# Attention block: which engine copies the turned probabilities and gathers the new keys' columns, and how its waits are ordered

### What is the reference?

```python
x = x + _L0_cond_ref(...)            # attention, 512 cached keys + 32 new ones
# in it, for each sequence b and head h (D = 128):
q = _rope(_rmsnorm(x @ Wq.T)); k = _rope(_rmsnorm(x @ Wk.T)); v = x @ Wv.T
k_all = concat([k_cache[block_table], k]); v_all = concat([v_cache[block_table], v])
scores = einsum('bqhd,bkhd->bhqk', q, k_all) * SCALE
scores = where(valid, scores, -1e30) # cached keys at or past cache_seqlens are masked
probs = softmax(scores)
o = einsum('bhqk,bkhd->bqhd', probs, v_all)   # then o @ Wo.T
x = x + lora1(x); x = x + lora2(x); x = x + lora3(x)
```

### Which lines change?

- All eight copies of turned probabilities of a sequence are ScalarE's, and so are the two copies of the turned new columns (`new_turned_out`).
- VectorE gathers the new keys' columns (`gather_new`) instead of GpSimd, just before it inverts the sums.
- `mask_scores` waits on the mask once for each sequence and then only on `qk_done`; its waits on `probs_ready`, `probs_turned` and `new_gathered` are gone. `nmax` has four columns instead of two.
- The order of the waits in `exponentials`, `turned_out`, `new_turned_out`, `normalize` and `turn_probs` is changed.

```diff
-        BY_VECTOR = HK - 1
...
-        nmax = sb("nmax", [P, 2])
+        nmax = sb("nmax", [P, RING])
...  GpSimd
-            def gather_new(b, half):
-
-                first = HALF_HEADS * half
-                wait_all(pool, pool_passed, (probs_ready, HK * b + HALF_HEADS * (half + 1)),
-                         (new_turned, HALVES * b + half - 1))
-                pool.tensor_copy(probs_new[:, half, :, :], probs[:, first:first + HALF_HEADS, CACHED:KEYS])\
-                    .then_inc(new_gathered, 1)
...
                 make_mask(par, seqlen_now[:, par:par + 1])
-                gather_new(pool.snap(b - 1), 0)
                 wait_all(pool, pool_passed, (mask_ready, b + 1), (pv_done, HK * (b - 1)))
                 fetch_values(par, vrow_now[:, par, :])
-                gather_new(pool.snap(b - 1), 1)
...  ScalarE
             def exponentials(i, n):
-                u, par = PAIR * i + n, n % 2
-                act.wait_ge(scores_masked, u + 1)
+                u = PAIR * i + n
                 if n % HALF_HEADS == 0:
                     wait(act, rsum_ready, (PAIR // HALF_HEADS) * i + n // HALF_HEADS - 1)
-                act.activation(probs[:, n % SLOTS, :], probs[:, n % SLOTS, :], ACT.Exp, bias=nmax[:, par:par + 1],
+                act.wait_ge(scores_masked, u + 1)
+                act.activation(probs[:, n % SLOTS, :], probs[:, n % SLOTS, :], ACT.Exp, bias=nmax[:, n % RING:n % RING + 1],
                                scale=-1.0, accum_out=sums[:, n % SLOTS:n % SLOTS + 1]).then_inc(probs_ready, 1)
 
             def turned_out(i, n):
                 u, par = PAIR * i + n, n % 2
+                wait(act, pv_done, u - 1)
                 act.wait_ge(probs_turned, u + 1)
-                wait(act, pv_done, u - 1)
-                if n % HK == (BY_VECTOR + 1) % HK:
-                    wait(act, probsT_ready, u)
                 act.copy(probsT[:, par, :, :].rearrange("k j q -> k (j q)"), ps[:, turn_bank(n), :])\
                    .then_inc(probsT_ready, 1)
 
+            def new_turned_out(i, n):
+
+                group, g_par = (PAIR // HALF_HEADS) * i + n // HALF_HEADS, (n // HALF_HEADS) % 2
+                wait(act, seq_done, 2 * i + n // HK)
+                act.wait_ge(new_turned, group + 1)
+                act.copy(probsT_new[:, g_par, :], ps[:, NEW_BANK, 0:P]).then_inc(probsT_new_ready, 1)
+
             def step(i, n):
-                if there(i, n - 5) and (n - 5) % HK != BY_VECTOR:
+                if (n - 6) % HALF_HEADS == HALF_HEADS - 1 and there(i, n - 6):
+                    new_turned_out(i, n - 6)
+                if there(i, n - 5):
                     turned_out(i, n - 5)
...  VectorE
             def mask_scores(i, n):
-                u, par = PAIR * i + n, n % 2
-
-                wait_all(dve, dve_passed, (qk_done, u + 1), (mask_ready, 2 * i + n // HK + 1),
-                         (probs_ready, u - 1), (probs_turned, u - SLOTS + 1),
-                         (new_gathered, (PAIR // HALF_HEADS) * i + n // HALF_HEADS - 1))
+                u = PAIR * i + n
+                if n % HK == 0:
+                    dve.wait_ge(mask_ready, 2 * i + n // HK + 1)
+                wait_all(dve, dve_passed, (qk_done, u + 1))
...
-            def invert_sums(i, n):
+            def gather_new(i, n):
 
                 u, first = PAIR * i + n, (n - HALF_HEADS + 1) % SLOTS
+                group, g_par = (PAIR // HALF_HEADS) * i + n // HALF_HEADS, (n // HALF_HEADS) % 2
                 dve.wait_ge(probs_ready, u + 1)
-                dve.reciprocal(rsum[:, (n // HK) % 2, (n // HALF_HEADS) % 2, :], sums[:, first:first + HALF_HEADS])\
-                   .then_inc(rsum_ready, 1)
-
-            def turned_out(i, n):
...
-            def new_turned_out(i, n):
...
+                wait(dve, new_turned, group - 1)
+                dve.tensor_copy(probs_new[:, g_par, :, :], probs[:, first:first + HALF_HEADS, CACHED:KEYS])\
+                   .then_inc(new_gathered, 1)
+
+                dve.reciprocal(rsum[:, (n // HK) % 2, g_par, :], sums[:, first:first + HALF_HEADS]).then_inc(rsum_ready, 1)
 
             def normalize(i, n, side):
 
                 b, places = 2 * i + n // HK, slice(2 * side, 2 * side + 2)
-                dve.wait_ge(seq_done, b + 1)
                 dve.wait_ge(rsum_ready, HALVES * (b + 1))
                 wait(dve, oT_ready, HALVES * b)
+                dve.wait_ge(seq_done, b + 1)
...  TensorE
             def turn_probs(i, n):
                 u = PAIR * i + n
-                pe.wait_ge(probs_ready, u + 1)
                 wait(pe, probsT_ready, u - 1)
                 if turn_bank(n) == NEW_BANK:
                     wait(pe, probsT_new_ready, (PAIR // HALF_HEADS) * i + n // HALF_HEADS)
+                pe.wait_ge(probs_ready, u + 1)
```

More of the change, by code:

```diff
@@ L769, in make_mask, with gather @@
                     .then_inc(mask_ready, 1)
-            def gather_new(b, half):
-                first = HALF_HEADS * half
-                wait_all(pool, pool_passed, (probs_ready, HK * b + HALF_HEADS * (half + 1)),
-                         (new_turned, HALVES * b + half - 1))
-                pool.tensor_copy(probs_new[:, half, :, :], probs[:, first:first + HALF_HEADS, CACHED:KEYS])\
-                    .then_inc(new_gathered, 1)
-            def prepare(i, par):
+            def gather(i, par):
                 b = pool.snap(2 * i + par)
@@ L796, in _ @@
             make_mask(1, seqlen[:, 1:2])
-            gather_new(0, 0)
             fetch_values(1, vrow[:, GATHERS:2 * GATHERS])
-            gather_new(0, 1)
             with pool.Fori(1, BATCH // 2) as i:
                 for par in range(2):
-                    prepare(i, par)
-            for half in range(HALVES):
-                gather_new(BATCH - 1, half)
+                    gather(i, par)
         @block.scalar
@@ L839, in step @@
                     split_high(i, n)
-            over_units(act, step, 5)
+            over_units(act, step, 6)
         @block.vector
@@ L867, in mask_scores @@
                                          mask[:, (n // HK) % 2, :].rearrange("q (a k) -> q a k", a=2),
-                                         1.0, 0.0 + 3e38, ALU.add, ALU.min, nmax[:, par:par + 1])\
+                                         1.0, 0.0 + 3e38, ALU.add, ALU.min, nmax[:, n % RING:n % RING + 1])\
                    .then_inc(scores_masked, 1)
-            def invert_sums(i, n):
+            def gather_new(i, n):
                 u, first = PAIR * i + n, (n - HALF_HEADS + 1) % SLOTS
+                group, g_par = (PAIR // HALF_HEADS) * i + n // HALF_HEADS, (n // HALF_HEADS) % 2
                 dve.wait_ge(probs_ready, u + 1)
-                dve.reciprocal(rsum[:, (n // HK) % 2, (n // HALF_HEADS) % 2, :], sums[:, first:first + HALF_HEADS])\
-                   .then_inc(rsum_ready, 1)
-            def turned_out(i, n):
[L880 to L885, removed]
-            def new_turned_out(i, n):
[L889 to L892, removed]
+                wait(dve, new_turned, group - 1)
+                dve.tensor_copy(probs_new[:, g_par, :, :], probs[:, first:first + HALF_HEADS, CACHED:KEYS])\
+                   .then_inc(new_gathered, 1)
+                dve.reciprocal(rsum[:, (n // HK) % 2, g_par, :], sums[:, first:first + HALF_HEADS]).then_inc(rsum_ready, 1)
             def normalize(i, n, side):
                 b, places = 2 * i + n // HK, slice(2 * side, 2 * side + 2)
-                dve.wait_ge(seq_done, b + 1)
                 dve.wait_ge(rsum_ready, HALVES * (b + 1))
                 wait(dve, oT_ready, HALVES * b)
+                dve.wait_ge(seq_done, b + 1)
                 dve.tensor_tensor(o_out[:, :, places, :].rearrange("q f h d -> q h f d"),
@@ L926, in step @@
                     mask_scores(i, n - 3)
[L927 to L930, removed]
                 if there(i, n - 1):
@@ L933, in step @@
                 if last_of_group(n - 4) and there(i, n - 4):
-                    invert_sums(i, n - 4)
+                    gather_new(i, n - 4)
             over_units(dve, step, TURN_LAG[1])
```

### Where does the old version spend its time?

How to read it: one execution, slowest core, us unless ns; L and a number is a source line. 1 busy time by engine, 2 the same in 40 slices (tenths; PEclk the granted TensorE clock), 3 DMA queues, 4 the chain that set the end, 5 groups by cost and what they waited for, 6 DMA issues and landing times. The chain is left out here.

```text
span 2337.1 us, 53149 instructions
## 1 busy us (share of the span) xinstructions
PE 2280.3 (98%) x15334; PEld 2021.8 (87%) x15334; DVE 1641.4 (70%) x2913; ACT 1567.2 (67%) x4297; POOL 921.0 (39%) x947
## 2 busy tenths in 40 slices
PE   9999999998998999999999999999978999999998
PEld 7888888888998999999999999999975777777776
DVE  6799999955887888888888888888866222222222
ACT  4888888856887888888888888888864222222222
POOL 1233333313443444444444444444414444444443
PEclk9999999999999999999999999999989999999999
DMA  5344434448997998889988899989957333333331
GB/s 203 89 137 136 129 110 129 122 141 278 350 337 260 305 307 287 302 295 307 301 301 293 295 307 302 301 297 293 307 181 222 95 98 100 94 98 100 94 97 61
DMA packets 422575, 494.27 MB, mean 211 GB/s; under 512 B 39605, under 2 KB 343269, under 8 KB 420072
## 3 DMA queue, kind: packets, MB, share of 16 engines
q1 hardware_dynamic: 376744, 346.16, 45.9%
q0 software_dynamic: 45760, 147.31, 19.1%
HBM read 289.90 MB, written 88.08 MB: 162 GB/s over the span
## 5 line engine op out<-in xcount | busy, mean ns | idle before, releaser
L985 PE MATMUL banks<-a_v,a_probsT 128*128 128x128 f32 x4096 | 544.7, 276 | 12.7 <-ACT a_probsT L830 8.5
L985 PEld LDWEIGHTS banks<-a_v,a_probsT 128*128 128x128 f32 x4096 | 500.6, 193 | 13.5 <-ACT a_probsT L830 9.0
L865 DVE CUSTOM_DVE_ANT_0 a_probs<-banks,a_mask 128x544 f32<-128x544 f32 x512 | 371.1, 725 | 148.6 <-PE banks L954 101.3
L821 ACT ACTIVATE a_probs<-a_probs,a_nmax 128x544 f32<-128x544 f32 x512 | 384.8, 752 | 62.9 <-DVE a_nmax L865 59.7
L952 PE MATMUL banks<-a_kqhi 128*128 128x272 f32 x1024 | 337.0, 329 | 5.1 <-DVE a_nmax L865 0.9
L830 ACT COPY a_probsT<-banks 128x512 f32<-128x512 f32 x448 | 262.2, 585 | 112.7 <-PE banks L964 84.1
L762 POOL DMA_INDIRECT a_v<-in_v_rows,a_vrow_now x248 | 293.9, 1185 | 98.1 <-issue 98.1
L1196 POOL DMA_INDIRECT f_down<-in_down,f_down_now x192 | 216.5, 1127 | 244.7 <-PE banks L1377 194.8
L964 PE MATMUL banks<-e_ident,a_probs 128*128 128x128 f32 x2048 | 307.5, 273 | 0.0
L544 PE MATMUL banks<-p_wh,p_xh 128*128 128x512 f32 x768 | 299.1, 390 | 2.5 <-DVE p_wl L410 1.9
L544 PE MATMUL banks<-p_wh,p_xl 128*128 128x512 f32 x768 | 298.8, 389 | 0.0
(11 more groups left out here) (131 smaller groups left out, 4483.4 us busy)
## 6 DMA issues: line engine op xcount, KB each, us to landing
a_kqraw<-a_kcache SPq DMA_DIRECT2D x448, 128.0 KB
e_first_keys<-a_kcache SPq DMA_DIRECT2D x432, 128.0 KB
q_scratch<-p_xstage SPq DMA_DIRECT2D x128, 256.0 KB, 2.8
o_scratch<-e_vout SPq DMA_DIRECT2D x128, 256.0 KB, 3.8
f_o_raw<-o_scratch SPq DMA_DIRECT2D x128, 256.0 KB, 2.9
e_first_keys<-q_scratch SPq DMA_DIRECT2D x32, 512.0 KB
a_kqraw<-q_scratch SPq DMA_DIRECT2D x32, 512.0 KB
p_wraw<-in_w_all SPq DMA_DIRECT2D x11, 1024.0 KB, 5.5
```

The source lines that it names most:

```text
L821: act.activation(probs[:, n % SLOTS, :], probs[:, n % SLOTS, :], ACT.Exp, bias=nmax[:, par:par + 1], scale=-1.0, accum_out=sums[:, n % SLO ...
L865: dve.tensor_tensor_reduce(probs[:, n % SLOTS, :].rearrange("q (a k) -> q a k", a=2), ps[:, 0:2, 0:HALF_KEYS], mask[:, (n // HK) % 2, :].r ...
L985: last = pe.matmul(ps[:, OUT_BANK + n % HALF_HEADS, out_cols(half)], probsT[:, par, j, :], v[:, b_par, j, D * (n % HK):D * (n % HK) + D], ...
```

### What were the times without the change?

| what | value |
|---|---|
| time, median of 3 runs | 2333.44 us (2327.34 to 2337.19) |
| profiled execution: its own time, its span | 2338.92 us, 2337.1 us |
| first and last masking of scores (L865) | 536.5 us, 1727.8 us |
| in 1000 to 1400 us: units masked | 175, so 8 units (one sequence) in 18.29 us |
| the same stretch: PE, DVE, ACT, POOL busy | 398.5, 345.2, 343.7, 174.0 of 400 us |
| the same stretch: granted TensorE clock, DMA share | 1.00, 0.90 |
| there, L884 (VectorE's copy of turned probabilities) | 21 of 686 ns |
| there, L892 (VectorE's copy of turned new columns) | 44 of 286 ns |
| there, L776 (GpSimd's gathering) | 44 of 290 ns |
| there, L998 (weighing of the new values, once a sequence) | 352 matmuls, 16.0 us |

### What was predicted before the run?

The loop of scoring and masking was taken to pace the attention, with ScalarE's load near TensorE's floor. Half of the stalls, 0.27 us a sequence over 64, gave 2333 - 17 = 2316 us, range 2297 to 2343.

### Faster or slower?

The kernel now needs 1.0% more time.

| | before | after |
|---|---|---|
| time, median | 2335.32 us (4 runs, 2327.34 to 2341.36) | 2356.51 us (4 runs, 2351.91 to 2369.09) |
| ratio after / before, 95% interval | | 1.0101 (1.0051 to 1.0151) |
| profiled execution: its own time, its span | 2338.92, 2337.1 us | 2355.75, 2353.9 us |
| first to last masking of scores | 1191 us (536.5 to 1727.8) | 1206 us (536.5 to 1742.7) |
| usual sequence (8 units) | 18.1 and 18.6 us in turn | 17.8 us, but every fourth mostly 20 to 23 us |

The account below looks back on a forecast made before the run.

Parts of the forecast that it names:

- not on the path: GpSimd in the attention: taking its gathering of new columns away was given no effect on the time.
- The loop of scoring and masking paces the stage: Attention: scoring and masking over one pair of banks sets the step, 2.10 us a unit fast and 2.44 slow.
- the stage can give back at most 0.54 us a sequence: Attention: a sequence takes 18.29 us and could take 17.75, so at most 34 us over 64 sequences.
- The floor: Attention: about 17.75 us a sequence, at 2.10 us a unit, 0.73 for new values and 0.22 for two turns.
- Half of the stalls go: Attention: 0.27 us a sequence saved, 17 us over 64, as TensorE and ScalarE cannot both run without stalls.
- Four waits fewer and lighter work on VectorE: VectorE: four waits gone and 0.69 + 0.57 us of copies swapped for two gatherings of about 0.25 start late maskings earlier.
- The ten copies: ScalarE: 17.2 us a sequence, near 17.8 with gaps; as pacer at 18.5, 13 us more, 2347 us; chance of slower 0.17.

### Why was the prediction wrong: it had half of the gain, and called the engine whose work gave it back "not on the path"?

The main cause of the slowdown: GpSimd used to gather columns ahead of the value fetches, and that gathering waited for the exponentials of head 3. It was what kept the 2 MB of fetches behind the last pages of the next keys. The change moved the gathering to VectorE, the fetches started 4 us earlier in a sequence, and the last key pages of every other load of one of the two key slots landed too late: ScalarE's waits for key pages went from 9.3 to 60.5 us. In the last 8 us of one such load the fetches moved 1.94 MB and the queue of the keys 0.64 MB; in the kernel before, with the fetches behind, that queue moved 2.37 MB in as long. With one wait more on GpSimd that holds the fetches back, and all the rest of the change kept, the kernel took 2309.7 us instead of 2356.5 (before: 2334.8), a ratio to before of 0.9902 (0.987 to 0.9934).

Point by point:

- *The loop of scoring and masking paces the stage, and the stage can give back at most 0.54 us a sequence.* The floor is right, the room a little short. An undisturbed sequence after takes 17.77 us against 18.37 us in the mean before; 17.75 was forecast as the floor, and 18.29 was taken for the sequence before. The room was 0.60 us.
- *Half of the stalls go, 17 us in all, since two busy engines will not both run without them.* Wrong in size, on the low side, and the reason did not hold. All of them went, 0.60 us a sequence: the masking starts 0.19 us after the scores' end for every head, where it was 0.23 to 0.45 us. With the new values loaded by one DMA the stage gave 35 us, with TensorE busy in all of 400 us of its middle and ScalarE in 362.6.
- *Four waits fewer and lighter work on VectorE both start the masking earlier.* Only the first did. With the four waits put back into the kernel that loads its new values by one DMA, and the copies still on ScalarE, the sequence took 18.47 us instead of 17.77 and the kernel 2341.8 us instead of 2304.6.
- *The ten copies make ScalarE almost as busy as TensorE, and may make it the pacer.* They did not. With the new values loaded by one DMA the kernel has all ten copies on ScalarE and ran 17.8 us a sequence, 2304.6 us in all. The load was sized too high: 17.2 us of a sequence, near 17.8 with gaps, was forecast, and 362.6 of 400 us, 16.1 of 17.8, was measured, since the recorded instructions overlap at their ends instead of leaving gaps. In the kernel after, ScalarE itself waited for key pages.
- *GpSimd's released work was not on the path.* This is the step that failed. It put the effect of the released work at nothing, and that effect cost the attention 50 us. The trace of the kernel before has GpSimd idle for 556.9 us ahead of its gatherings, waiting for the exponentials. That looks like slack. It was a delay that spaced two streams of DMAs. The question not asked was what stands behind the gathering in GpSimd's order, and what its early start would meet. The row of the kernel before (us, times, longest):

```profile
POOL a_probs_new L776 <- ACT a_probs L821: 556.9, 128, 12.7
```

The account of the attention, from first to last masking: it took 1191 us before and 1156.5 us with all of the change and one DMA for the new values (536.4 to 1693.0 us), 35 us less, of which 32 are 53 sequences at 0.60 us each. Against those 1156.5 us the 1206 us after hold 50 us of late keys and what follows from them. Gained 35, lost 50, the stage is 15 us longer.

Two conditions make the keys late, and removing either is enough. One is the early fetch. The other is SyncE, which is up to 2.5 us late with every other load, for it issues some 24 DMAs a sequence and reads page numbers once in two. At 17.8 us a sequence a late load has 15.3 us left. With the fetches starting 8.6 to 8.9 us after the load it needed 18.3 to 20.6; with the fetches held back to 11.4 us after it, 14.6 us was enough in most sequences; with the new values loaded by one DMA every load in the middle of the stage began on time, had 17.6 us and kept within them with the fetches 10.9 us after it. The waits are no steady toll but a cycle of four sequences: after a stall of 2.6 to 5.1 us the keys of the next sequences are split later, so SyncE has to wait for a free slot and starts its next two loads on time; then it is late again. Letting the fetches go early in the kernel before, with nothing else changed, brought 17 waits instead of one, but only 0.38% of time (0.23 to 0.52%), since its slower step left 16.5 us for a late load and the fetches came 9.8 us after it began.

The Trainium skill, "DMA: Bandwidth & Descriptors", section "Queues, rings and completion order", says that each DMA engine takes turns among the queues that have work for it, a packet at a time. That agrees with these traces, where the fetches are on queue q0 and the keys on q1: fetches issued 1.0 us ahead of the last four pages (997.66 and 998.67 us) went with the keys landing 6.7 us after the last issue (1001.4 to 1008.1), and from 1000 to 1008 us both queues moved data, 1.94 and 0.64 MB. With the fetches held back the keys of such a load were there within 2.5 us of the last issue (991.7 to 994.2). The order of single packets within an engine was not read from a trace.

The price of the four waits is that of the instructions themselves. All four were met at least 2.3 us before the scores were, in 240 maskings of the kernel before; and there the time from the scores to the masking rises with the instructions that VectorE's sequencer has on record between them, from 0.22 us with one to 0.55 us with five, some 0.08 us each. What stays open is what each of the four is worth alone, and what dropping them gives with the copies left on VectorE: no run did either.

### What carries over to other kernels?

Before you take work off an idle engine, list what stands behind it in that engine's order: a transfer there will start earlier, and it may meet another transfer whose deadline is tight. Look for the engine that issues DMAs back to back without a wait of its own (here SyncE, 1.0 us of waits in 400); a faster step leaves its late loads less time. On the engine of a tight loop put the wait that is met last at the end of the list, and drop those that another wait implies: here that was worth 0.60 us in 18.37, eight maskings.

### What did the runs show of the hardware?

- Waits that are already met are not free behind the one that blocks: with four of them and their register arithmetic behind the wait on the scores, the masking started 0.23 to 0.51 us after the scores' end in the medians by head, without them 0.19 us. Each instruction more on record between the two added some 0.08 us (0.22 us with one, 0.55 with five).
- What SyncE spends on a DMA did not grow with its size: the new values of a sequence took it 2.97 us as four DMAs of 32 KB and 0.64 us as one of 128 KB, and the queries of a sequence, one DMA of 512 KB, 0.36 us.
- Two streams of DMAs on two queues slow each other: the queue of the keys moved 2.37 MB in 8 us almost alone, and 0.64 MB in 8 us beside fetches that moved 1.94 MB.
- A stall of some 4 us has an aftermath on TensorE's clock. Around the wait that ended at 1008.10 us the window rows of the kernel after show TensorE busy for 3.92 of 5 us and for 2.89 of 4, with a granted clock of 1.00 while the gap opened and 0.80 and 0.77 in the 8 us after it, as the mean of stretches at the two levels of 2.4 and 1.2 GHz (columns as above):

```profile
1003.00:1008.00 5.00, 3.92 (x34) 3.70 (x32) 2.65 (x6) 1.37 (x4) 0.37 (x3) 1.00 1.04 396
1008.00:1012.00 4.00, 2.89 (x18) 2.87 (x19) 2.59 (x5) 3.90 (x10) 1.42 (x1) 0.80 1.06 368
1012.00:1016.00 4.00, 4.00 (x30) 4.00 (x29) 2.91 (x10) 3.04 (x8) 0.69 (x1) 0.77 1.01 324
```
